# Layer two's self-attention starts scoring with two of its eight value units made

**Profile.** How to read it: one execution, slowest core, us unless ns; L and a number is a source line. 1 busy time by engine, 2 the same in 40 slices (tenths; PEclk the granted TensorE clock), 3 DMA queues, 4 the chain that set the end, 5 groups by cost and what they waited for, 6 DMA issues and landing times.

```text
span 396.1 us, 7180 instructions; the slowest of 8 cores (394.9 to 396.1 us)
## 1 busy us (share of the span) xinstructions
PE 364.9 (92%) x2603; PEld 291.0 (73%) x2603; DVE 290.5 (73%) x611; ACT 238.0 (60%) x521; POOL 229.9 (58%) x334
## 2 busy tenths in 40 slices
PE   0899999999999989999999999998899989989987
PEld 0767656766666668898999998975576656888877
DVE  2678498787888995487763997558999985579472
ACT  1557666776768774358644515236989989333372
POOL 3599920030529994349840839597869972172760
PEclk9999999999999999999999999999999999999999
DMA  6833002013143223003300041410101113020000
GB/s 192 299 106 103 6 2 79 11 46 95 39 160 114 91 67 104 0 2 108 118 17 1 17 171 56 157 54 2 53 2 53 55 57 104 2 95 14 0 2 26
DMA packets 8834, 26.53 MB, mean 67 GB/s; under 512 B 1216, under 2 KB 2528, under 8 KB 8800
## 3 DMA queue, kind: packets, MB, share of 16 engines
q1 hardware_dynamic: 8512, 25.87, 20.4%
q10 hardware_dynamic: 288, 0.21, 0.3%
HBM read 25.82 MB, written 0.26 MB: 66 GB/s over the span
## 4 chain that ended last, share of the span: by engine, by line
PE 46%; DVE 24%; ACT 21%; issue 4%; POOL 4%; DMA 2%; ACTq 0%; DVEq 0%
PE bank L568 28%; ACT probs L1169 10%; PE bank L681 6%; ACT probs_t_or_rot L1176 4%; PE bank L668 4%; DVE neg_max L1570 3%; ACT probs L1183 3%; DVE probs L1590 3%; DVE qk_or_ff_low L1536 2%; PE bank L913 2%; PE bank L652 2%; DMA cond_and_vec<-cond_and_vec_dram 2%; PE bank L884 1%; DVE probs_t_or_rot L1583 1%; DVE ada_sums L1444 1%
## 5 line engine op out<-in xcount | busy, mean ns | idle before, releaser
L1169 ACT ACTIVATE probs<-bank,neg_max 128x512 f32<-128x512 f32 x96 | 65.7, 696 | 13.4 <-DVE neg_max L1570 13.4
L1570 DVE TENSOR_REDUCE neg_max<-bank 128x1 f32<-128x512 f32 x96 | 62.5, 679 | 4.8 <-PE bank L652 4.7
L668 PEld LDWEIGHTS bank<-ident,probs 128*128 128x128 f32 x384 | 41.0, 141 | 21.4 <-issue 9.9
L668 PE MATMUL bank<-ident,probs 128*128 128x128 f32 x384 | 54.2, 280 | 2.3 <-ACT probs L1183 1.6
L681 PE MATMUL bank<-probs_t_or_rot,v_or_q 128*64 128x256 f32 x384 | 46.7, 385 | 0.6
L1176 ACT ACTIVATE probs_t_or_rot<-bank 128x512 f32<-128x512 f32 x72 | 39.7, 603 | 8.2 <-PE bank L668 8.2
L1590 DVE TENSOR_SCALAR probs<-probs,recips 128x512 f32<-128x512 f32 x64 | 43.6, 722 | 1.1
L430 POOL TENSOR_TENSOR qk_or_ff_low<-stage,qk_or_ff_high 128x256 fp32r<-128x256 f32 x56 | 41.9, 780 | 3.3 <-ACT qk_or_ff_high L1099 2.7
L568 PE MATMUL bank<-h_high,qk_or_ff_high 128*128 128x256 f32 (+1 forms) x150 | 38.5, 338 | 4.4 <-DVE qk_or_ff_low L1536 3.2
L681 PEld LDWEIGHTS bank<-probs_t_or_rot,v_or_q 128*64 128x64 f32 x384 | 26.9, 136 | 17.7 <-issue 7.4
L568 PE MATMUL bank<-h_low,qk_or_ff_high 128*128 128x256 f32 (+1 forms) x150 | 35.6, 319 | 2.2 <-DVE h_low L1427 2.2
(11 more groups left out here) (139 smaller groups left out, 883.2 us busy)
## 6 DMA issues: line engine op xcount, KB each, us to landing
stage<-w_out_dram SPq DMA_DIRECT2D x12, 512.0 KB, 3.5
stage<-w_qk_dram SPq DMA_DIRECT2D x7, 512.0 KB, 5.5
stage<-w_ff_dram SPq DMA_DIRECT2D x6, 512.0 KB, 3.6
stage<-ada_w_dram SPq DMA_DIRECT2D x5, 512.0 KB, 3.8
stage<-w_v_dram SPq DMA_DIRECT2D x4, 512.0 KB, 6.4
stage<-w_xq_dram SPq DMA_DIRECT2D x4, 512.0 KB, 3.6
stage<-ctx_k_dram SPq DMA_DIRECT2D x4, 384.0 KB, 4.0
stage<-ctx_v_dram SPq DMA_DIRECT2D x4, 384.0 KB, 6.3
```

The costliest lines, as they stand in the source:

```text
L668: ins = pe.transpose(bank[TURN_BANKS[i % 2]][:, jt * P:jt * P + P], probs[:, i, jt * P:jt * P + P], ident[:, :])
L1169: act.activation(probs[:, i, :], bank[SCORE_BANKS[i]][:, :], ACT.Exp, bias=neg_max[:, n % 8:n % 8 + 1], scale=1.0, accum_out=sums[:, n % 8 ...
L1570: dve.tensor_reduce(neg_max[:, n % 8:n % 8 + 1], bank[SCORE_BANKS[i]][:, :], AX.X, ALU.max, negate=True).then_inc(z.neg_max, 1)
```

**Old kernel.**

| | us |
|---|---|
| measured, median of 3 | 397.97 (397.71 to 411.96) |
| the profiled execution: its time | 397.94 |
| its span, slowest core (core 3) | 396.1 |
| PE busy | 364.9 (92%) |
| DVE busy | 290.5 (73%) |
| ACT busy | 238.0 (60%) |
| POOL busy | 229.9 (58%) |
| chain that ended last | PE 46%, DVE 24%, ACT 21% |

**Task.**

```python
# layer 0, last step: gated feed-forward
p = h @ ff_w1 + ff_b1
a, gate = jnp.split(p, 2, axis=-1)
x = a * jax.nn.gelu(gate, approximate=False) @ ff_w2 + ff_b2 + x

# layer 1, first step: self-attention (16 heads of 64, D = 256, 512 tokens)
attn_in = _adaln(x, cond, ln1_w, ln1_b, g1_w, g1_b, b1_w, b1_b)
q = _heads(attn_in @ wq)
k, v = jnp.split(attn_in @ wkv, 2, axis=-1)
q, k = _rope(q, sq, cq), _rope(_heads(k), sk, ck)
sim = jnp.einsum('bhnd,bhmd->bhnm', q, k) * DH ** (-0.5)
o = jnp.einsum('bhnm,bhmd->bhnd', jax.nn.softmax(sim, axis=-1), _heads(v))
x = merged(o) @ wo + bo + x
# then cross-attention and feed-forward of layer 1
```

**Modification.** The value units are reordered (all tiles of the first half of the channels, then of the second). Two are made ahead of slot 0; units 2, 3 and 4 go into slot 0, and units 5, 6 and 7 into slots 1, 2 and 3. The output tiles of layer one go ahead of all value units. The keys of the first pair are projected, rotated and split in two halves of tokens, the first ahead of the last normalisation. The second pair's query split moves into slot 0. Two small activations load the Gelu and Exp tables ahead. GpSimd's splits of three weight chunks are cut into their high and low parts, with the normalisation steps between them.

```diff
-V1_BANKS = [0, 1, 2, 3] * 2
+V1_BANKS = [0, 1, 4, 5, 6, 4, 4, 4]
...
@@ GpSimd: do_split is cut into do_high (copy) and do_low (subtract)
-        do_split("out2_0", "out2_1", "v1_1")
+        do_split("out2_0", "out2_1")
+        do_high("v1_1")
         norm_std(6)
+        do_low("v1_1")
+        do_high("qk1_0")
         add_bias(3, 0)
-        do_split("qk1_0")
+        do_low("qk1_0")
+        do_high("qk1_1")
         norm_std(7)
-        do_split("qk1_1")
-        for s in range(2):
-            rotate_q(s)
-            rotate_k(s)
+        rotate_q(0)
+        rotate_first_k()
+        do_low("qk1_1")
+        rotate_q(1)
+        rotate_k(1)
...
@@ TensorE, turn(g, i)
+                if k == 3 and i < 2 and g == 0:
+                    pe.wait_ge(z.v, 3 + i)
+                if k == 3 and i == 0 and 0 < g < HP // 2:
+                    pe.wait_ge(z.v, g + 5)
@@ TensorE, slots of self_attention
                     if k == 3 and s == 0:
-                        pe.wait_ge(z.v, 2 * TT - 2)
+                        pe.wait_ge(z.v, 2)
                     score(s, a, 0)
...
-                    if k == 3 and s == 0:
-                        pe.wait_ge(z.v, 2 * TT)
                     score(s, a, 2)
...
+                    if k == 3 and s == 0:
+                        project_v(3, 2, V1_BANKS[2])
+                        project_v(3, 3, V1_BANKS[3])
                     if k == 3 and s + 2 < HP:
                         next_qk(s + 2, 1)
+                    if k == 3 and s == 0:
+                        pe.wait_ge(z.q_cos, 4)
+                        project_v(3, 4, V1_BANKS[4])
+                    elif k == 3 and s < HP // 2:
+                        pe.wait_ge(*turned_done(3, s - 1, 2))
+                        project_v(3, s + 4, V1_BANKS[s + 4])
+                    if k == 3 and s == 1:
+                        pe.wait_ge(z.v, 5)
@@ TensorE, feed-forward and the way into slot 0
-            if n == FT + 5:
+            if n == FT + 4:
                 norm_turn(6)
...
-        for u in range(2 * TT):
...
-            project_v(3, u, V1_BANKS[u])
-            if u == 0:
-                out_half(2, 1, 2 * FT)
+        for t in tiles(1):
+            inner_ready(2, 2 * FT - 3)
+            out_begin(2, t, FT - 3, (sig[2].inner, 2 * FT - 3))
+        for t in tiles(1):
+            inner_ready(2, 2 * FT)
+            out_end(2, t, FT - 3, (sig[2].inner, 2 * FT))
+        pe.wait_ge(sig[2].gated, 2 * FT)
+        project(3, 0, 0, O_BANK, tokens(0), sig[3].q_proj)
+        project(3, 0, 1, PROJ_BANK, tokens(0), sig[3].first_k_proj)
+        project_v(3, 0, V1_BANKS[0])
+        norm_turn(7)
+        project_v(3, 1, V1_BANKS[1])
+        h_ready(7)
+        pe.wait_ge(sig[3].first_k_rot, 2)
+        project(3, 0, 1, PROJ_BANK, tokens(1), sig[3].k_proj)
+        pe.wait_ge(sig[3].q_cos, 2)
+        project(3, 1, 0, O_BANK, tokens(0), sig[3].q_proj)
+        pe.wait_ge(sig[3].k_cos, 2)
+        project(3, 1, 1, PROJ_BANK, slice(0, N), sig[3].k_proj)
         self_attention(3)
@@ ScalarE, slots of self_attention(3)
+                if s == 0:
+                    q_high(k, 1, None)
                 if s + 1 < HP:
                     k_high(k, s + 1, None)
...
                 exp(s, 3)
+                if s == 0:
+                    v_out(k, 2, V1_BANKS[2])
+                    v_out(k, 3, V1_BANKS[3])
                 normalise(s, 0)
                 if s + 2 < HP:
                     q_high(k, s + 2, None)
                 normalise(s, 1)
+                if s < HP // 2:
+                    v_out(k, s + 4, V1_BANKS[s + 4])
@@ ScalarE, before the slots
         h_out(4)
+        preload(ACT.Gelu)
...
-        for u in range(2 * TT):
...
-        q_high(3, 1, None)
+        preload(ACT.Exp)
+        v_out(3, 0, V1_BANKS[0])
+        h_out(7)
+        q_high(3, 0, None)
+        first_k_high()
+        v_out(3, 1, V1_BANKS[1])
+        k_high(3, 0, None)
         self_attention(3)
@@ VectorE
+        def second_k_rotate():
+            z, at = sig[3], tokens(1)
+            dve.wait_ge(z.k_proj, 1)
+            dve.tensor_tensor(rot_k[:, 0, at], bank[PROJ_BANK][:, at], rope_cos[:, at], ALU.mult)\
+                .then_inc(z.k_cos, 1)
+            dve.stream_shuffle(rot_k[:, 1, at], bank[PROJ_BANK][:, at], SWAP).then_inc(z.k_cos, 1)
+            dve.wait_ge(z.k_cos, 2)
+            dve.tensor_tensor(rot_k[:, 1, at], rot_k[:, 1, at], rope_sin[:, at], ALU.mult)\
+                .then_inc(z.k_sin, 1)
+            dve.wait_ge(z.k_sin, 1)
+            dve.tensor_tensor(rot_k[:, 0, at], rot_k[:, 0, at], rot_k[:, 1, at], ALU.add)\
+                .then_inc(z.k_sum, 1)
...
-        norm_apply(7)
+        norm_apply(7, [0])
+        q_cos(0)
+        norm_apply(7, [1])
+        first_k_cos()
         h_out(7)
-        q_cos(0)
-        k_cos(0)
         q_low(3, 0, None)
+        second_k_rotate()
+        first_k_low()
+        second_k_low()
         q_cos(1)
-        k_low(3, 0, None)
         k_cos(1)
-        q_low(3, 1, None)
         self_attention(3)
@@ VectorE, slots of self_attention(3)
                     turned_out(s - 1, 1)
+                if s == 0:
+                    q_low(k, 1, None)
                 if s + 2 < HP:
                     q_cos(s + 2)
...
-           3: [(c, t) for half in range(2) for c in range(2)
-               for t in range(half * HT, half * HT + HT)]}
+V_UNITS = {k: [(c, t) for c in range(2) for t in range(TT)] for k in (0, 3)}
```

More of the change, by code:

```diff
@@ L127, in build @@
     stats, mv, rstd = sb("stats", [P, TT, 6]), sb("mv", [P, TT, 2]), sb("rstd", [P, TT, 1])
-    minus_half, eps, zero = (sb(n, [P, 1]) for n in ("minus_half", "eps", "zero"))
+    minus_half, eps, zero, unused = (sb(n, [P, 1]) for n in ("minus_half", "eps", "zero", "unused"))
     h_t = sb("h_t", [P, KT, HALF])
@@ L213, in build @@
                 s.k_sum = sem(f"{name}_k_sum")
+                s.first_k_proj, s.first_k_rot = sem(f"{name}_first_k_proj"), sem(f"{name}_first_k_rot")
+                s.first_k_sin, s.first_k_sum = sem(f"{name}_first_k_sin"), sem(f"{name}_first_k_sum")
+                s.first_k_high, s.first_k = sem(f"{name}_first_k_high"), sem(f"{name}_first_k")
         elif k % 3 == 1:
@@ L414, in pieces, with do_high, do_low @@
             return [slice(at, at + min(PIECE, width)) for at in range(0, width, PIECE)]
+        def do_high(name):
+            c = chunks[name]
+            pool.wait_ge(*c.arrived)
+            if c.free:
+                pool.wait_ge(*c.free)
+            for at in pieces(c.width):
+                ins = pool.tensor_tensor(c.high[:, at], c.raw[:, at],
+                                         zero[:, 0:1].to_broadcast([P, PIECE]), ALU.add)
+            ins.then_inc(*(c.high_done[0], 1))
+        def do_low(name):
+            c = chunks[name]
+            pool.wait_ge(*c.high_done)
+            for at in pieces(c.width):
+                ins = pool.tensor_tensor(c.low[:, at], c.raw[:, at], c.high[:, at], ALU.subtract)
+            ins.then_inc(c.done[0], 1)
         def do_split(*names):
             for name in names:
[L418 to L431, removed]
+                if chunks[name].rounds == "pool":
+                    do_high(name)
+                do_low(name)
         def scale_ada_0(c):
@@ L475, in rotate_k, with rotate_first_k @@
             ins.then_inc(z.k_sum, 1)
+        def rotate_first_k():
+            z, at = sig[3], tokens(0)
+            pool.wait_ge(z.first_k_rot, 2)
+            pool.tensor_tensor(rot_k[:, 1, at], rot_k[:, 1, at], rope_sin[:, at], ALU.mult)\
+                .then_inc(z.first_k_sin, 1)
+            pool.wait_ge(z.first_k_sin, 1)
+            pool.tensor_tensor(rot_k[:, 0, at], rot_k[:, 0, at], rot_k[:, 1, at], ALU.add)\
+                .then_inc(z.first_k_sum, 1)
         def rotate_q(s):
@@ L1139, in k_high, with first_k_high, preload @@
                 src = bank[bank_of][:, :]
-            act.activation(k_parts(s % 2)[0], src, ACT.Copy).then_inc(z.k_high, 1)
+            at = tokens(1) if k == 3 and s == 0 else slice(0, N)
+            act.activation(k_parts(s % 2)[0][:, at], src[:, at], ACT.Copy).then_inc(z.k_high, 1)
+        def first_k_high():
+            z, at = sig[3], tokens(0)
+            act.wait_ge(z.first_k_sum, 1)
+            act.activation(k_parts(0)[0][:, at], rot_k[:, 0, at], ACT.Copy).then_inc(z.first_k_high, 1)
+        def preload(function):
+            act.wait_ge(pool_setup, 3)
+            act.activation(unused[:, :], zero[:, :], function)
         def v_out(k, u, to):
@@ L1401, in renew, with norm_apply @@
                 norm_stats(norm_of(k + 1, t // HT), t % HT)
-        def norm_apply(m):
+        def norm_apply(m, only=range(HT)):
             half = NORMS[m][1]
             for i, t in enumerate(tiles(half)):
+                if i not in only:
+                    continue
                 dve.wait_ge(rstd_steps, 2 * (HT * m + i + 1))
@@ L1545, in k_cos, with first_k_cos, first_k_low, second_k_low @@
```

(26 more changed lines are left out.)

**Outcome.** The kernel needs nearly the same time, 0.24% less.

| | before | after |
|---|---|---|
| median of 16 runs, us | 398.48 | 397.62 |
| ratio, 95% interval | | 0.9976 (0.9966 to 0.9986) |
| span of the profiled execution, slowest core, us | 396.1 | 395.8 |
| spans of its eight cores, us | 394.9 to 396.1 | 393.9 to 395.8 |

The kernel is 0.24% faster, about 1 us. On a second chip the ratio was 0.9989 (0.9974 to 1.0005), a gain that is not clear of the noise. Five of the 16 executions before and six of the 16 after were in a slower state of the chip and took 411 us or more (after: the slowest cores at a granted clock of 0.89 to 0.93); the ratio leaves them out, the medians do not.

What follows compares the result with a forecast made beforehand. TensorE was taken to set the time, its 3.47 us of idle time bounding the gain; less 0.8, 1.3 and about 0.5 us, 0.8 us was gained. The forecast was 397.2 us, range 394.8 to 399.4 us.

Steps and rivals of the forecast that it cites:

- The slots are full, so a unit adds its whole 1.4 us.: Slots 0 to 3 of layer two's attention: TensorE already busy 8.2 of 8.4 us, so each grows about 1.4 us per unit.
- the 3.47 us of idle time: TensorE's idle time from layer one's end through the early attention slots, 1.69 + 1.33 + 0.45 us, claimed to bound the gain.
- The waits for the first normalised rows, 1.33 us, would go.: TensorE's idle time in the 9.50 us stretch after slot 0: 1.33 us of waits for normalised rows should disappear.
- the 1.69 us of idle time ahead of slot 1: TensorE idle for 1.69 of 28.00 us, from layer one's end to the second slot of layer two's attention.
- The wait for the last tokens' low parts would stay at 0.8 us, and little else would change.: Before slot 0: 0.81 us stays, one value unit and half a key projection being too short to cover VectorE's four steps.
- A new wait of 1.3 us ahead of pair two's query projection.: TensorE would wait an estimated 1.3 us while VectorE rotates and splits two key halves and rotates the next pair.
- The early table loads save almost nothing.: The preloaded table's 1.28 us already run beside the row maximum that the exponential needs, so almost nothing is saved.
- The strongest way to be slower: turns that wait for a value copy behind two normalisations.: ScalarE's value copy also stands behind a query copy; stalling TensorE 1 us in each of three slots gives near 400.2 us.
- The forecast sum of 0.8 us: Total predicted gain: 3.47 us idle, minus 0.8 kept wait, 1.3 new wait and about 0.5 other idle time.

**Why the prediction was right, and where it was not.**

The forecast was 397.2 us with a range of 394.8 to 399.4; the kernel took 397.62 us, 0.9976 (0.9966 to 0.9986) of before. Direction, size and range held, though on a second chip the gain was not clear of the noise (0.9989, 0.9974 to 1.0005).

**The main cause** of the gain is that the moved value units do TensorE's work in time that TensorE had spent waiting. With the units alone put back ahead of slot 0 and everything else left as changed, the kernel took 1.0034 (1.0022 to 1.0046) of before, and the attention ended 3.0 us later than in the changed kernel. The gain also needs the early load of the Gelu table: without the early table loads the attention ended 0.3 and 0.7 us later on the two cores that could be compared at full clock, where the whole change had gained 0.78 us. The gain is small because the new way into slot 0 loses most of what the slots give. At full clock (core 3), in us:

| stretch | change of its length | value units added or taken, at 1.41 us | gained |
|---|---|---|---|
| end of the feed-forward to first score | -6.81 | -8.46 | -1.65 |
| slot 0 | +4.70 | +4.23 | -0.47 |
| slot 1 | +0.34 | +1.41 | 1.07 |
| slots 2 and 3 | +1.74 | +2.82 | 1.08 |
| slots 4 and 5 | -0.68 | 0 | 0.68 |
| sum | -0.71 | 0 | 0.71 |

Up to the start of slot 4 losses and gains cancel to 0.03 us. What is left of the gain appears in slots 4 and 5, whose work did not change; with the units put back ahead of slot 0 these slots took 8.38 and 8.39 us again.

Point by point:

- **"The slots are full, so a unit adds its whole 1.4 us."** This step failed. It took TensorE's busy time, 16.35 of 16.80 us in slots 2 and 3, for work. With a unit each they took 18.54 us, 0.87 us more a slot, and the next slot, with unchanged work, fell from 8.38 to 7.83 us, and its busy time from 8.20 to 7.83 us for the same 58 matmuls. For the same reason the 3.47 us of idle time were no bound on what a new order can give. What busy time hid shows on the weight loads. Over slots 2 to 4 of the kernel before (the view of waits, core 3: total, times, longest) they waited for ScalarE's normalised rows:

```profile
PEld bank L668 <- ACT probs L1183: 2.9, 8, 0.5
```

  Over the same slots after, no wait put down to those rows is left; the largest entry, for which the view names no releaser ("issue"), is:

```profile
PEld bank L697 <- issue: 2.2, 6, 0.4
```

  All waits of weight loads together fell only from 5.9 to 5.3 us in those slots, so this view shows what was waited for, and the lengths of the slots show what it cost. The Trainium skill says this under "Perfetto Trace Analysis", section Identifying the Most-Contended Engine: matmul busy share is no measure of how close TensorE is to its limit, the busy share of weight loads is a better one. The trace agrees with the first half: matmuls were busy 97% of slots 2 and 3, each of which took in 1.41 us of work for 0.87 us. On the second half it says little: weight loads were busy 11.30 of 16.80 us there (67%) and 13.13 of 18.54 (71%) with the units.
- **The waits for the first normalised rows, 1.33 us, would go.** Right: no matmul of slot 1 shows one after.
- **A wait that the forecast did not name.** Of the 1.69 us of idle time ahead of slot 1 it kept 0.8, and so counted the other 0.88 as gained. That was a wait ahead of the key projection of pair two, in slot 0; two value units now stand there, and it went.
- **The wait for the last tokens' low parts would stay at 0.8 us, and little else would change.** Too low: 1.06 us, with 0.20 for the last normalised tile and 0.36 for the rotated half key beside it.
- **A new wait of 1.3 us ahead of pair two's query projection.** Its size was right, 1.38 us; its price was not. With a value unit put into it, on the second chip, slot 0 shrank by 0.8 us and slot 1 grew by 0.7, because its first turns then waited for ScalarE, so at full clock only about 0.1 us reached the end. On two of eight cores of that chip a lower clock followed the unfilled wait, and those ended 0.7 to 0.9 us after the rest. The slowest core counts, and with the wait filled the median fell by 0.5 us (397.50 to 396.98 us).
- **The early table loads save almost nothing.** Right for Exp, whose load lies in a wait for the row maximum. Wrong for Gelu, which was not looked at: without the early loads TensorE waits 0.43 us in the feed-forward, and the attention ended 0.3 us later on one core at full clock and 0.7 us on another. The early load only made up for what else the change cost in the feed-forward, which took 36.08 us before, 36.04 after, and 36.34 and 36.76 without the early loads.
- **The strongest way to be slower: turns that wait for a value copy behind two normalisations.** It did not happen. Slots 2 and 3 took 9.27 us each, which is 7.83 + 1.41 + 0.03.

The forecast sum of 0.8 us thus came out by luck, through errors that cancel. Slots 1 to 5 gave 2.83 us where the sum counted 1.33, and the way into slot 0 with slot 0 itself lost 2.12 us where it counted about 0.4 (1.3 lost, 0.88 gained).

**What to carry to other kernels.**

Where TensorE looks full, find a stretch with the same work that was not held up, or take one unit out or in, and compare lengths: here 58 matmuls were busy for 8.20 us in a slot that was held up and for 7.83 us in one that was not. Moving work behind a dependent start pays only where the slot it goes to has waits to fill, so price the work by the slot's growth; here 1.41 us of work cost 0.87, and the first slot without a unit behind them ran 0.55 us shorter. Before closing a single wait, ask which engine ends the next wait: a shorter slot 0 only made slot 1 wait for ScalarE.

**What the runs showed of the hardware.**

- The same idle time lowered the granted clock on some cores and not on others. On one chip the 1.38 us wait, with 1.05, 0.37 and 0.18 us of idle time in the 6 us ahead of it, was followed by a mean granted clock of 0.61 over the next 3 us on core 0, so partly at the lower of the two levels (1.2 GHz), while core 2, with the same waits to within 0.02 us, stayed at 2.4 GHz. What decides between the cores no run here shows.
- A lower clock was partly absorbed. Core 0's slot 0 was 1.5 us longer than core 2's (11.39 to 9.92), slot 1 was 0.65 us shorter (9.20 to 9.85), and the attention ended 0.9 us later.
- A table load took 1.28 us, and the Gelu activation began 1.30 us after the load had begun (212.72 to 214.02). The Trainium skill, "ScalarE: Activation LUTs", section What ACT_TABLE_LOAD costs, has the same load time and adds a drain that makes a switch about 2.66 us. Between load and activation this trace has no room for one, and there the measurement decides; whether one precedes the load it cannot show, since ScalarE was idle for 6.16 us before.
